# Selecting two table rows per node block on TensorE instead of one, with ScalarE making the one-hots

**Trace summary.** One profiled execution on the slowest core, in us unless ns is written; L12 is line 12 of the kernel. 1 busy time (PEld: TensorE's weight loads), 2 busy tenths in 40 slices (PEclk: granted clock), 3 DMA queues, 4 the chain that ended last, 5 costly groups with the idle time before them and its releaser, 6 DMA issues.

```text
span 8378.2 us, 225640 instructions
## 1 busy us (share of the span) xinstructions
PE 6263.1 (75%) x76870; PEld 5315.9 (63%) x76870; DVE 6168.2 (74%) x21602; ACT 2613.1 (31%) x6112; POOL 5425.9 (65%) x5678
## 2 busy tenths in 40 slices
PE   3666757667766884667659999699979999576775
PEld 2666646566665663333338988598858988465664
DVE  8666655555556997777757888588858887599996
ACT  0222212222222331111115555355535555111111
POOL 1777777777772224777756776477747776477775
PEclk9755555655557875666669999799979999677777
DMA  1100010000002111111111111111111111111111
GB/s 58 53 2 2 2 20 19 16 16 16 16 16 58 48 46 48 34 34 34 34 25 31 29 29 29 22 29 29 29 22 29 29 29 35 28 32 32 32 32 31
DMA packets 500185, 242.59 MB, mean 29 GB/s; under 512 B 303194, under 2 KB 482308, under 8 KB 497139
## 3 DMA queue, kind: packets, MB, share of 16 engines
q0 software_dynamic: 181056, 98.01, 7.1%
q1 hardware_dynamic: 319064, 143.79, 7.0%
HBM read 170.60 MB, written 70.68 MB: 29 GB/s over the span
## 4 chain that ended last, share of the span: by engine, by line
POOL 30%; PE 23%; issue 21%; DVE 18%; DMA 5%; DVEq 2%; ACT 1%; SPq 0%; POOLq 0%; ACTq 0%
PE bank L1610 15%; POOL rows L635 13%; POOL d_sorted L610 8%; POOL d_slots L610 7%; DVE comb L1257 4%; DMA d_sorted<-row_st,pos_st 3%; PE bank L1488 2%; DVE comb L1281 2%; PE bank L1588 2%; DVE window L1298 2%; DVE conv L1098 1%; POOL comb L645 1%; DVE conv L1049 1%; PE bank L1600 1%; DVE bank L1268 1%
## 5 line engine op out<-in xcount | busy, mean ns | idle before, releaser
L635 POOL DMA_INDIRECT rows<-d_tab,idx_st x3567 | 3402.4, 954 | 1504.6 <-issue 1057.0
L1791 ACT ACTIVATE conv<-bank 128x512 f32<-128x512 f32 x1476 | 1395.4, 1102 | 744.4 <-PE bank L1588 737.4
L1610 PE MATMUL bank<-comb 128*128 128x160 bf16 x16740 | 1236.2, 234 | 99.2 <-DVE comb L1281 68.0
L1610 PEld LDWEIGHTS bank<-comb 128*128 128x128 bf16 x16740 | 1162.8, 98 | 148.7 <-DVE comb L1281 97.8
L610 POOL DMA_INDIRECT d_sorted<-row_st,pos_st x984 | 943.6, 959 | 338.5 <-issue 304.4
L610 POOL DMA_INDIRECT d_slots<-pay_st,pos_st x784 | 758.2, 967 | 250.5 <-issue 248.4
L1419 PE MATMUL bank<-conv 128*128 128x25 f32 x3536 | 857.1, 369 | 0.0
L1419 PEld LDWEIGHTS bank<-conv 128*128 128x128 f32 x3536 | 821.7, 302 | 0.0
L1257 DVE TENSOR_SCALAR comb<-comb,colid 128x384 bf16<-128x384 f16 x1860 | 506.5, 336 | 376.9 <-PE bank L1610 370.9
L1588 PE MATMUL bank<-fill,conv 32*128 32x64 f32 x23616 | 742.9, 273 | 0.0
L1488 PE MATMUL bank<-ident,conv 128*128 128x128 f32 x3936 | 707.3, 355 | 27.2 <-DVE conv L1098 27.2
(11 more groups left out here) (315 smaller groups left out, 11456.0 us busy)
## 6 DMA issues: line engine op xcount, KB each, us to landing
rows<-d_tab,idx_st POOLq DMA_INDIRECT x3567
comb<-d_lo SPq DMA_DIRECT2D x372, 96.0 KB
d_sorted<-comb SPq DMA_DIRECT2D x16, 1107.0 KB
rows<-d_sorted SPq DMA_DIRECT2D x123, 144.0 KB, 2.2
d_blk<-conv SPq DMA_DIRECT2D x246, 66.0 KB
d_sorted<-row_st,pos_st POOLq DMA_INDIRECT x984, 2.1
d_slots<-pay_st,pos_st POOLq DMA_INDIRECT x784, 2.1
comb<-d_lo_a SPq DMA_DIRECT2D x248, 32.0 KB
```

The lines of the kernel that those rows point to most:

```text
L635: pool.indirect_dma_start(out=rows[b][:, r * f:(r + 1) * f], out_offset=None, in_=D[f"tab{l}"], in_offset=bass.IndirectOffsetOnAxis(ap=idx ...
L1610: last = mm(spread_x[:, j, :, :], oh[:, k, j * P:(j + 1) * P], xparts[:, part, :, :].rearrange("p (a k) f -> p k a f", k=LO)[:, k, :, :], ...
L1791: last = cp(view[:, i, :, :, :], bank[4 + i][:, :].rearrange("p (j b k) -> p j b k", j=R, k=16), ACT.Copy)
```

**Old kernel.**

| | before |
|---|---|
| median of 3 runs | 8387.1 us |
| lowest, highest | 8375.98, 8389.85 us |
| profiled execution, its time | 8379.93 us |
| profiled execution, span | 8378.2 us |
| TensorE busy | 6263.1 us (75%) |
| VectorE busy | 6168.2 us (74%) |
| ScalarE busy | 2613.1 us (31%) |
| GpSimd busy | 5425.9 us (65%) |

**Computes.**

```python
# second layer: L1
q = (x @ Wq).reshape(N, H, D); k = (x @ Wk).reshape(N, H, D); v = (x @ Wv).reshape(N, H, D)
scores = einsum('ehd,ehd->eh', q[dst], k[src]) * inv_sqrt_d
m = segment_max(scores, dst); e = exp(scores - m[dst])
denom = segment_sum(e, dst); msg = segment_sum(e[:, :, None] * v[src], dst)
out = x + (msg / maximum(denom, 1e-16)).reshape(N, H * D) @ Wo
# last layer: L3, the same form with 4 heads of 32 and the mean over heads
s = einsum('hef,hef->eh', Q[:, receiver], K[:, sender]) * scale
```

**Patch.** In the second and last attention layers TensorE makes two of the eight columns (thirty matmuls a group) and GpSimd gathers six. The one-hots move from VectorE (five `is_equal` operations a group, 128x128) to ScalarE: five `Abs` operations on 128x256 give the distance of a source number to each row number, and one `Relu` of 1 - distance over all five gives ones where it is zero. ScalarE makes them two groups ahead, into two buffers used in turn. VectorE multiplies both columns' results with the selector and adds the five candidates in three additions instead of one reduction. The second column's results of the second layer go to another PSUM bank, so the statistics of that layer move to bank 0. Some semaphores are merged.

```diff
-COLS = (0, R - 1, R - PEC, R - PEC, R - PEC, R - 1)
+ATTC = {1: 2, 5: 2}
+XA = 2
+COLS = (0, R - ATTC[1], R - PEC, R - PEC, R - PEC, R - ATTC[5])
...
-        oh_a = comb[:, 2400:2400 + LO * 64].bitcast(BF).rearrange("p (k s) -> p k s", k=LO)
-        chosen_a = {l: comb[:, 2720:2720 + HI * f].rearrange("p (a c) -> p a c", c=f) for l, f in GF.items()}
-        spread_a = {l: bank[7][:, 0:HI * f].rearrange("p (a c) -> p a c", c=f) for l, f in GF.items()}
-        lo_row_a = [comb[:, 3040 + b * 64:3040 + (b + 1) * 64].bitcast(HF) for b in range(RING)]
+        oh_a = {l: [wide[:, u * 640:u * 640 + LO * n * 64].bitcast(BF).rearrange("p (k s) -> p k s", k=LO) for u in range(2)] for l, n in ATTC.items()}
+        away_a = {l: wide[:, 1280:1280 + LO * n * 64].bitcast(HF).rearrange("p (k s) -> p k s", k=LO) for l, n in ATTC.items()}
+        chosen_a = {l: wide[:, 1920:1920 + n * HI * GF[l]].rearrange("p (j a c) -> p j a c", j=n, c=GF[l]) for l, n in ATTC.items()}
+        spread_a = {l: [bank[(7, 1)[j]][:, 0:HI * GF[l]].rearrange("p (a c) -> p a c", c=GF[l]) if l == 1 else
+                        bank[7][:, j * HI * F:(j + 1) * HI * F].rearrange("p (a c) -> p a c", c=F) for j in range(n)] for l, n in ATTC.items()}
+        lo_row_a = {l: [comb[:, 2400 + b * 128:2400 + b * 128 + n * 64].bitcast(HF) for b in range(RING)] for l, n in ATTC.items()}
...
                         sp.wait_ge(s_onehot, (l - 1) * (G + 1))
-                    k, row, src = (P, lo_row_a[b], "lo_a") if l in ATT else (PEC * P, lo_row[b], "lo")
-                    sp.dma_start(row[:, :], D[src].rearrange("(a n) -> a n", a=1)[:, bass.ds(g * k, k)].to_broadcast([P, k])).then_inc(s_lo[b], 16)
+                    if l in ATT:
+                        sp.dma_start(lo_row_a[l][b][:, :], D["lo_a"].rearrange("(g n) -> g n", n=XA * P)[bass.ds(g, 1), (XA - ATTC[l]) * P:].to_broadcast([P, ATTC[l] * P])).then_inc(s_lo[b], 16)
+                    else:
+                        sp.dma_start(lo_row[b][:, :], D["lo"].rearrange("(a n) -> a n", a=1)[:, bass.ds(g * PEC * P, PEC * P)].to_broadcast([P, PEC * P])).then_inc(s_lo[b], 16)
...
+                c.add(v.tensor_scalar(less_col[:, k:k + 1], part_f[:, :], -1.0, float(-k * P), ALU.mult, ALU.add))
...
-                def onehot(b, due):
-
-                    dve.wait_ge(s_lo[b], due)
-                    for k in range(LO):
-                        last = v.tensor_scalar(oh_a[:, k, :], lo_row_a[b][:, :], colid[:, k:k + 1], None, ALU.is_equal)
-                    last.then_inc(s_onehot, 1)
-
-                def choose(g, b, o):
+                def choose(g, b):
 
                     n = (l - 1) * G + g + 1
+                    x, ch = ATTC[l], chosen_a[l]
                     dve.wait_ge(s_pg, (l - 1) * (G + 1) + g + 1)
-                    onehot((b + 1) % RING, o * 16 + 16 * ((l - 1) * (G + 1) // RING + (b + 1) // RING + 1))
-                    v.tensor_tensor(chosen_a[l], spread_a[l],
-                                    hi_sel_a[:, bass.ds(g, 1), :].rearrange("p g a -> p (g a)").unsqueeze(2).to_broadcast([P, HI, f]), ALU.mult).then_inc(s_chosen, 1)
+                    for j in range(x):
+                        last = v.tensor_tensor(ch[:, j, :, :], spread_a[l][j],
+                                               hi_sel_a[:, bass.ds(g, 1), XA - x + j, :].rearrange("p g a -> p (g a)").unsqueeze(2).to_broadcast([P, HI, f]), ALU.mult)
+                    last.then_inc(s_chosen, 1)
+                    mine = rows[b][:, (R - x) * f:R * f].rearrange("p (j c) -> p j c", c=f)
                     dve.wait_ge(s_chosen, n)
-                    v.tensor_reduce(rows[b][:, (R - 1) * f:R * f], chosen_a[l].rearrange("p a c -> p c a"), AX.X, ALU.add).then_inc(s_sel, 1)
+                    v.tensor_tensor(ch[:, :, 0:2, :], ch[:, :, 0:2, :], ch[:, :, 2:4, :], ALU.add).then_inc(s_tree, 1)
+                    dve.wait_ge(s_tree, 2 * ((a - 1) * G + g) + 1)
+                    v.tensor_tensor(ch[:, :, 0, :], ch[:, :, 0, :], ch[:, :, 1, :], ALU.add).then_inc(s_tree, 1)
+                    dve.wait_ge(s_tree, 2 * ((a - 1) * G + g) + 2)
+                    v.tensor_tensor(mine, ch[:, :, 0, :], ch[:, :, 4, :], ALU.add).then_inc(s_sel, 1)
                     dve.wait_ge(s_sel, n)
...
-                        choose(g, b, o)
+                        choose(g, b)
...
-                def spread_rows(g):
+                def spread_rows(g, u):
 
                     pe.wait_ge(s_onehot, (l - 1) * (G + 1) + g + 1)
                     if not (isinstance(g, int) and g == 0):
                         pe.wait_ge(s_chosen, (l - 1) * G + g)
                     table = xparts_a[l].rearrange("p k (a t) f -> p k t a f", t=LO)
-                    for k in range(LO):
-                        for part_x in range(3):
-                            last = mm(spread_a[l], oh_a[:, k, :], table[:, part_x, k, :, :],
-                                      start=(k == 0 and part_x == 0), stop=(k == LO - 1 and part_x == 2))
+                    for j in range(ATTC[l]):
+                        for k in range(LO):
+                            for part_x in range(3):
+                                last = mm(spread_a[l][j], oh_a[l][u][:, k, j * P:(j + 1) * P], table[:, part_x, k, :, :],
+                                          start=(k == 0 and part_x == 0), stop=(k == LO - 1 and part_x == 2))
                     last.then_inc(s_pg, 1)
 
                 def ask(g, u, o):
                     if l:
                         query(g, u, o)
-                        spread_rows(g)
+                        spread_rows(g, u)
...
-                def body(g, u, o):
+                def onehots(g, u, b, o):
+
+                    act.wait_ge(s_lo[b], 16 * ((l - 1) * (G + 1) // RING + 1) + 16 * o)
+                    if not (isinstance(g, int) and g == 0):
+                        act.wait_ge(s_onehot, (l - 1) * (G + 1) + g)
+                    for k in range(LO):
+                        last = cp(away_a[l][:, k, :], lo_row_a[l][b][:, :], ACT.Abs, bias=less_col[:, k:k + 1])
+                    last.then_inc(s_abs, 1)
+                    if not (isinstance(g, int) and g < 2):
+                        act.wait_ge(s_pg, (l - 1) * (G + 1) + g - 1)
+                    act.wait_ge(s_abs, (a - 1) * (G + 1) + g + 1)
+                    cp(oh_a[l][u], away_a[l], ACT.Relu, bias=ones[:, 0:1], scale=-1.0).then_inc(s_onehot, 1)
+
+                def body(g, u, o, b=None, ob=None):
                     exps(g)
                     carries(g - 1)
                     carry_in(g)
                     outs(g - 2, u, o - 1)
                     spread(g - 1)
+                    if l and not (isinstance(g, int) and g == G - 1):
+                        onehots(g + 2, u, b, ob)
                 act.wait_ge(s_tabr, l + 1)
                 act.wait_ge(s_samer, {0: 32, 1: 64, 5: 80}[l])
                 carry_in(0)
+                if l:
+                    act.wait_ge(s_tabw, tabw[l])
+                    act.wait_ge(s_xparts, l)
+                    onehots(0, 0, 0, 0)
+                    onehots(1, 1, 1, 0)
                 exps(0)
+                if l:
+                    onehots(2, 0, 2, 0)
                 exps(1)
                 carries(0)
                 carry_in(1)
                 spread(0)
-                body(2, 0, 1)
-                body(3, 1, 1)
-                with act.Fori(2, (G - 1) // 2) as i:
-                    body(2 * i, 0, i)
-                    body(2 * i + 1, 1, i)
+                if l:
+                    onehots(3, 1, 3, 0)
+                body(2, 0, 1, 0, 1)
+                body(3, 1, 1, 1, 1)
+                if l == 0:
+                    with act.Fori(2, (G - 1) // 2) as i:
+                        body(2 * i, 0, i)
+                        body(2 * i + 1, 1, i)
+                else:
+                    with act.Fori(1, (G - 3) // RING) as i:
+                        for m in range(RING):
+                            body(RING * i + m, m % 2, 2 * i + m // 2, (m + 2) % RING, i + (m + 2) // RING)
+                    for g in range(G - 3, G - 1):
+                        body(g, g % 2, g // 2, (g + 2) % RING, (g + 2) // RING)
...
```

More of the change, by code:

```diff
@@ L256, in build @@
         less_big = sb("less_big", [H, 1])
-        hi_sel_a = sb("hi_sel_a", [P, G, HI], BF)
-        lo_ha = sb("lo_ha", [G, P], HF)
+        hi_sel_a = sb("hi_sel_a", [P, G, XA, HI], BF)
+        lo_ha = sb("lo_ha", [G, XA * P], HF)
+        less_col = sb("less_col", [P, LO])
         GF = {1: 2 * F, 5: F}
@@ L261, in build @@
         rest_a = {1: wide[:, 1600:3200].rearrange("p (t f) -> p t f", f=2 * F), 5: num1_end.rearrange("p (t f) -> p t f", f=F)}
-        oh_a = comb[:, 2400:2400 + LO * 64].bitcast(BF).rearrange("p (k s) -> p k s", k=LO)
-        chosen_a = {l: comb[:, 2720:2720 + HI * f].rearrange("p (a c) -> p a c", c=f) for l, f in GF.items()}
-        spread_a = {l: bank[7][:, 0:HI * f].rearrange("p (a c) -> p a c", c=f) for l, f in GF.items()}
```

(54 more changed lines are left out.)

**Estimate beforehand.** The prediction took the second layer's loop through VectorE's sums, selection and TensorE's spread to bind, at 9.5 us a group. 8387 + 92 (second layer) - 10 (last layer) = 8469, rounded to 8465 us, range 8300 to 8535.

**Outcome.** New time over old: 1.0206, so slower.

The changed kernel takes 8555.7 us (8554.2 to 8556.6, four runs); the kernel before took 8382.7 us beside it. The ratio is 1.0206, 95% interval 1.0193 to 1.0219: 173 us slower.

What follows compares the result with a forecast made beforehand.

Steps and rivals of the forecast that it cites:

- Slower: Whole kernel: the forecast sign, 8465 us from 8387, with a chance of 0.58 for slower and 0.34 for faster.
- That TensorE takes back what GpSimd gives: Both layers: six gathers for seven would free 308 us if nothing else bound, but TensorE was expected to take this back.
- That ScalarE has room in both layers, being 15 to 17% busy: Both layers: ScalarE was said to have room at 15 to 17% busy; no time was added for its one-hots.
- The ring of 9.5 us through VectorE's sums and selection: Second layer: 3.7 us of other links plus 5.8 us of spread, 0.75 us over GpSimd's 8.75, so +92 us.
- The window: Second layer: the wait for it, with TensorE's small matmuls, fills the time that one-hots leaving VectorE would free; no separate size.
- The clock: Second layer's spread: thirty matmuls take 3.87 us for the first half, about 1.95 for the second at full clock.
- strongest case for a faster kernel: Full clock through the spread, thirty matmuls in 4.0 us, both layers about 8.0 to 8.3 us a group: 8270 us; faster 0.34.
- The last layer: Last attention layer: VectorE ends near 8.35 us a group and TensorE's loop near 8.7, about -10 us.
- TensorE's loop of 8.05 us without the new matmuls: Last layer: estimated loop time before adding fifteen 160-column matmuls of 0.094 us each, 1.4 us less some clock gain.

**Why the prediction was right in direction and wrong in size.**

The forecast was 8465 us, 8300 to 8535; the kernel took 8555.7. Slower was right. The loss was 173 us, where 78 were forecast (8465 against the 8387 it started from), and the time lies 21 us beyond the range.

**The main cause.** The loss lies in the second layer (+170.6 us), where the change closes a ring of waits between TensorE and ScalarE: the spread of thirty matmuls 5.7 us, the small rescaling matmuls 0.64, the start of ScalarE's copy of their result with issue about 0.4, ScalarE's one-hots 3.45, 10.3 us a group. GpSimd's seven gathers had taken 8.75. ScalarE makes the one-hots behind that copy, so making them two groups ahead buys no time. Right behind this ring stands a second of about 10 us a group, through the block store, a register load and the window load (the query rows of a group) on SyncE's queue. With the distances (five of ScalarE's six one-hot operations) made ahead of the copy and the window asked for a group earlier, the same instructions took 8347.0 us, 209 less than the change, and the second layer 182.7 us less. In that layer the distances moved alone gave 9.2 us, and the window alone 1.1.

**That TensorE takes back what GpSimd gives.** The prediction said that GpSimd, which had set the pace, would be relieved and the loop through TensorE would bind instead. Right, though it was another ring through TensorE that bound. GpSimd's gathers in the second layer fell from 80 to 58 in 100 us, with 3.0 us of waiting a group.

**That ScalarE has room in both layers, being 15 to 17% busy.** This step failed. It had room by share (46% busy after), not in its order. It waits 3.79 us for TensorE in front of the copy and begins the one-hots only then, and TensorE's next spread waits for them. The prediction costed them as work taken from VectorE and put them at nothing on ScalarE; they are a link of 3.45 us that the next spread needs. With one column in the second layer and the one-hots in the same place (about 2.4 us there) the kernel took 8368.9 us and they cost nothing; it is their time in series with the longer spread that counts.

**The ring of 9.5 us through VectorE's sums and selection.** The prediction held this one for the longest. It is mis-sized, and not the one that bound. It was put at 5.8 us for the spread and 3.7 for the other links. In the kernel with both other rings opened, spreads of 4.24 and 5.80 us took turns, with 4.23 us after the first (3859.26 to 3863.49) and 3.07 after the second (3869.29 to 3872.36). So the other links took 3.65 us in the mean, close to the forecast, and the spread 5.02 instead of 5.8; the period was 8.70. That second layer took 1061.1 us against 1073.2 before, 12 less, where this ring had been forecast to cost 92 more. ScalarE's distances are still 9.6% of the chain of waits in it, so no run has this ring quite alone.

**The window.** The prediction named the wait for it only as something that fills TensorE's idle time. Asking for it earlier was worth nothing in the changed kernel's second layer (1242.7 us against 1243.8), but its late arrival hid the gain of moving the distances.

**The clock.** The prediction had the spread start at half the clock and end at the full one. That was right, 0.50 and then 1.00. Its strongest case for a faster kernel, a full clock through the whole spread and 8.0 to 8.3 us a group, came half true once both rings were opened: every second spread ran at the full clock (4.24 us, 1.00 throughout, in the one read finely), and the period was 8.70.

**The last layer.** Forecast -10 us, measured -9.1, which is a period of 8.73 us. The way to it is less sure than the number. The forecast had VectorE at 8.35 us a group and TensorE's loop at 8.7, but its own terms for VectorE (8.2 busy, 0.9 out, 0.6 in) add up to 7.9, and that is about what VectorE was busy, 8.0 us (91.8 in 100). TensorE's loop of 8.05 us without the new matmuls was an estimate that no row shows. The chain of waits in this layer runs over both engines, and a wait for the window of 0.37 us a group is part of it: with the window asked for earlier the layer took 1051.6 us, 13 less. So that the number was met is in part luck.

**What to carry to other kernels.**

An engine that is 16% busy may still have no room. Look where in its program order the new work goes, what the instruction ahead of it waits for, and who waits for its result; if both are the same engine, the new work and that engine's work stand in series, and their sum has to stay under the time of a group. A buffer that is two groups deep helps only if the producer's order lets it run ahead.

Before taking a column from the engine that sets the period, add up every ring with the length that it will have after the change, those over a DMA queue with blocking stores too. Here two came out at 10.3 and about 10 us against the 8.75 that had set the pace. Where two are near each other, open both before judging either: here each alone gave 9.2 and 1.1 us in the layer, and both together 182.7.

**What the runs showed of the hardware.**

The same thirty 320-column matmuls took 4.24 us in one group and 6.73 in another of one run, the one with the distances made ahead of the copy. The slow one came after a group in which TensorE had stood idle 2.88 us for VectorE's sums and then 1.30 us for the window, the fast one after 1.47 us of idle time. With the window asked for earlier too, spreads after 1.47 us of idle time took 4.24 and 4.23 us, and one after 2.52 us took 5.80. So in these groups a longer wait ahead of a spread was paid twice, once as idle time and again in clock. In 0.5 us stretches of that last run the granted clock was 1.00 throughout the 4.24 us spread, and 0.50, then 1.00, in the 5.80 us one:

```profile
3855.00:3855.50 0.50, 0.50 (x7) 0.39 (x6) 0.46 (x2) 0.00 (x0) 0.50 (x1) 1.00 0.34 63
...
3864.00:3864.50 0.50, 0.50 (x3) 0.30 (x2) 0.31 (x2) 0.00 (x0) 0.50 (x1) 0.50 0.29 68
...
3868.00:3868.50 0.50, 0.50 (x6) 0.35 (x5) 0.50 (x2) 0.50 (x3) 0.42 (x1) 1.00 0.12 29
```

On SyncE's queue 2.8 us passed from the issue of the row of numbers to that of the window (3856.76 to 3859.57 in the changed kernel), with a register loaded from DRAM between them, and some 2.0 us more until the window had landed (2.01 us in the chain of waits at 3850.83, for the window before).
